# Mamba scan of a four-layer kernel: y moved into channel layout

## The chip, the cores and the metric

The kernel runs as one program on one core of a Trainium2 chip. Its time is the device time of one execution in microseconds, the median of the runs; the profile is one more execution, recorded by the hardware profiler. The engines named below are PE (matrix products, with PEld for its weight loads), DVE (vector), ACT (activations), POOL and SP (which issues the transfers).

## What is computed

Four sublayers on 1024 tokens of 512 channels, each x + layernorm(f(layernorm(x))): attention, a gated feed-forward, a Mamba2 layer and a LoRA layer. The change touches the Mamba2 layer alone: 128 heads of 64 channels in 8 groups, 2 batches of 512 tokens (the first two axes are flattened), chunks of 128 tokens.

```python
gate, xBC, dt = split(hidden @ in_proj_w.T)
xBC = silu(causal_conv(xBC, width 4));  x, B, C = split(xBC)
dt = clip(softplus(dt + dt_bias), 0.001, 100);  dA = dt * A
cs = cumsum(dA over the chunk)
xdt = x * dt
scores = (C . B) * where(l >= s, exp(cs[l] - cs[s]), 0)
Ydiag = scores @ xdt
states = B . (exp(cs[-1] - cs) * xdt);  state = state * exp(cs[-1]) + states
Yoff = exp(cs) * (C . state_before)
y = (Ydiag + Yoff + x * D) * silu(gate)
out = (y * rsqrt(mean(y^2 in the group) + eps) * norm_w) @ out_proj_w.T
```

## The kernel before

`four_layers` runs its phases one after the other, with a barrier between them. `mamba_steps_phase` computes dt and its cumulative sums for all heads and stores the parameters per group in DRAM. `mamba_groups_phase` (from line 1233) is the scan. It loops over the 8 groups of 16 heads; a group has, for each of the 2 batches, 18 projected tiles of 128 channels by 512 tokens (B, C, eight of x, eight gates) and 4 chunks of 128 tokens.

The order of the work is written out by hand: `one_batch(b)` (line 1352) gives one list of steps, and each engine runs through the whole list, does its own part of every step and waits on semaphores. What stands ahead of an instruction in the list stands ahead of it on its engine. The list of a batch first has the scan of its chunks among the gate projections, and then the outputs of its chunks among the projections of the next batch's B, C and x.

The steps are these. "in" (line 1830): twelve fp32r products of 512 columns for one tile, through helper `mm3` (lines 87 to 89, so these lines show in the profile), into one of two banks ps_a; the weights come by SP (`load_w`, line 1463), are split into a high part on ACT (line 1600) and a low part on POOL (line 1545), two tiles ahead. "tap" on ACT (line 1628) and "conv" on DVE (line 1697, three operations) make the convolution, "silu" on ACT finishes it. "turn_x" (line 1844) transposes a tile of x on PE into the bank ps_t, and "tok" on ACT (line 1647) copies it to x_tok, tokens on partitions. "front" and "front_2" make C.B (line 1854) and, by two bf16 products for four heads, the exponents in banks ps_l (lines 1866, 1868); ACT takes exp (line 1657), DVE multiplies by C.B (line 1713). "xdt" on DVE (line 1722) multiplies x by dt, and POOL makes xdd from it (line 1561). "middle" has the product of state and C ("off", line 1875, 512 columns), the diagonal product of 16 heads ("diag", line 1885: weights dec of 128 columns, 64 columns of xdt streamed) and the states ("st", line 1893); all three use the two banks ps_y, and DVE evicts them (lines 1732 to 1762), off with a multiplication by exp(cs) from par; POOL scales the state (line 1577) and prepares y = x * D ("skip", line 1569). y has tokens on partitions. "turn_y" (line 1906) transposes it back, eight blocks into ps_t and ps_out, and DVE multiplies by the gate (line 1768). "lo" makes the split of y (lines 1663, 1775) and squares it on ACT (line 1668). "back" (line 1909) is the output projection of a chunk, 24 products, and the sum of squares as eight products with a column of ones into ps_l (line 1923). "acc" adds it to the accumulator (lines 1781, 1582, 1786). "wo" splits the output weights (lines 1614, 1687) in the first batch of a group.

## Time and profile before

| | us |
|---|---|
| median of 3 runs | 3493.05 |
| lowest, highest | 3491.28, 3500.23 |
| span of the profiled execution | 3485.5 |
| of it the scan with its tail | about 1216 to 3368 |
| PE busy, whole span | 3161.4 |

The span reaches from the first to the last instruction of one execution. The page gives each engine's busy time; the table of stretches gives the same for parts of the span, with the granted clock of PE; the timeline gives single instructions, where the distance from one start to the next is what an operation of PE takes of it, since its products overlap; the groups by line give a mean duration and the idle time before.

### The profile page before, as it was taken

Reading aid. Unit: us, or ns where it says so; the run is one execution under the profiler, and the core shown is the slowest. Engines: PE = TensorE matmul, PEld = TensorE weight load, DVE = VectorE, ACT = ScalarE, POOL = GpSimd, SP = SyncE. Lnnn points to the kernel's source line nnn. Section 1 sums busy time; section 2 is a strip of 40 time slices with the busy share of each in tenths; the row PEclk is TensorE's granted clock in tenths of the full one; section 3 lists DMA queues with packets and bytes.
Section 4 is the critical chain, followed back from the end, with each engine's and each line's share of the span. In section 5 each row is a group of like instructions: output and inputs, shape, how many; then the busy total and the mean of one; then the engine's idle time right before and its main releaser. Section 6 shows DMA issues by size and latency. Waiting matters only on the chain. (4 is left out here: it accounts for less than half of the span.)

```text
span 3485.5 us, 50029 instructions
## 1 busy us (share of the span) xinstructions
PE 3161.4 (91%) x15852; PEld 2496.1 (72%) x15852; DVE 1876.4 (54%) x3703; ACT 1486.3 (43%) x2664; POOL 891.0 (26%) x682
## 2 busy tenths in 40 slices
PE   7999999999697499999999999999999999999957
PEld 5777877778586367777777777777777777777745
DVE  4556555555442265555556556556556555546532
ACT  4334333333351264454454454454454454544421
POOL 2111111110000042432332333332433433423310
PEclk9999999999798599999999999999999999999966
DMA  2101001000120221111111111111111111111001
GB/s 65 29 21 30 21 22 30 22 27 7 57 72 25 75 66 46 39 53 50 39 48 55 39 48 54 37 44 55 42 42 55 44 38 55 45 38 52 25 25 42
DMA packets 92098, 146.42 MB, mean 42 GB/s; under 512 B 23089, under 2 KB 23969, under 8 KB 91617
## 3 DMA queue, kind: packets, MB, share of 16 engines
q1 hardware_dynamic: 91856, 143.50, 14.1%
q8 instruction: 115, 1.88, 0.2%
q14 instruction: 127, 1.03, 0.1%
HBM read 136.38 MB, written 7.08 MB: 41 GB/s over the span
## 5 line engine op out<-in xcount | busy, mean ns | idle before, releaser
L1545 POOL TENSOR_TENSOR scan_w_lo<-scan_w_raw,scan_w_hi 128x512 fp32r<-128x512 f32 x288 | 399.7, 1388 | 791.9 <-ACT scan_w_hi L1600 791.9
L87 PE MATMUL scan_ps_a<-all_xnT_hi,scan_w_hi 128*128 128x512 f32 x1152 | 499.8, 434 | 46.9 <-DVE scan_cv L1697 27.1
L1697 DVE SCALAR_TENSOR_TENSOR scan_cv<-scan_ps_a,scan_conv,scan_cv 128x511 f32<-128x511 f32 (+2 forms) x480 | 359.0, 748 | 192.5 <-ACT scan_cv L1628 181.2
L88 PE MATMUL scan_ps_a<-all_xnT_lo,scan_w_hi 128*128 128x512 f32 x1152 | 458.9, 398 | 0.0
L89 PE MATMUL scan_ps_a<-all_xnT_hi,scan_w_lo 128*128 128x512 f32 x1152 | 458.1, 398 | 0.0
L1885 PEld LDWEIGHTS scan_ps_y<-scan_xdt,scan_dec 128*128 128x128 f32 x2048 | 257.2, 206 | 94.9 <-DVE scan_tmp L1732 57.4
L1885 PE MATMUL scan_ps_y<-scan_xdt,scan_dec 128*128 128x64 f32 x2048 | 268.4, 293 | 48.7 <-DVE scan_tmp L1732 26.5
L87 PEld LDWEIGHTS scan_ps_a<-all_xnT_hi,scan_w_hi 128*128 128x128 f32 x1152 | 223.7, 194 | 110.5 <-issue 55.1
L1713 DVE TENSOR_TENSOR scan_dec<-scan_dec,scan_cb 128x512 f32<-128x512 f32 x256 | 183.4, 757 | 212.7 <-ACT scan_dec L1657 211.8
L89 PEld LDWEIGHTS scan_ps_a<-all_xnT_hi,scan_w_lo 128*128 128x128 f32 x1152 | 222.0, 193 | 49.9
L88 PEld LDWEIGHTS scan_ps_a<-all_xnT_lo,scan_w_hi 128*128 128x128 f32 x1152 | 223.1, 194 | 42.4
L471 ACT ACTIVATE attn_prob<-attn_prob,attn_row_min 128x128 f32<-128x128 f32 (+3 forms) x256 | 144.2, 563 | 247.6 <-DVE attn_row_min L561 245.0
L1628 ACT ACTIVATE scan_cv<-scan_ps_a,scan_conv 128x512 f32<-128x512 f32 x160 | 123.7, 773 | 273.5 <-PE scan_ps_a L89 273.4
L87 PE MATMUL scan_ps_out<-scan_wo_hi,scan_yg_hi 128*128 128x512 f32 x512 | 209.9, 410 | 9.1 <-DVE scan_yg_lo L1775 9.1
L88 PE MATMUL scan_ps_out<-scan_wo_lo,scan_yg_hi 128*128 128x512 f32 x512 | 204.8, 400 | 0.0
L89 PE MATMUL scan_ps_out<-scan_wo_hi,scan_yg_lo 128*128 128x512 f32 x512 | 204.6, 400 | 0.0
L1600 ACT ACTIVATE scan_w_hi<-scan_w_raw 128x512 fp32r<-128x512 f32 x288 | 179.8, 625 | 22.6 <-DMA scan_w_raw<-in_m_w_in 22.6
L1657 ACT ACTIVATE scan_dec<-scan_ps_l 128x512 f32<-128x512 f32 x256 | 139.3, 596 | 65.2 <-PE scan_ps_l L1868 64.5
L1582 POOL TENSOR_TENSOR scan_rstd<-scan_ms,scan_half 128x1 f32<-128x1 f32 x64 | 35.2, 550 | 499.8 <-DVE scan_ms L1781 499.8
L1652 ACT ACTIVATE scan_cb<-scan_ps_l 128x128 f32<-128x128 f32 x64 | 17.7, 277 | 312.2 <-PE scan_ps_l L1854 312.2
L692 PE MATMUL attn_ps_o<-attn_probT,attn_val 128*128 128x512 f32 (+3 forms) x512 | 148.8, 433 | 0.7 <-DVE attn_probT L577 0.7
L422 POOL TENSOR_TENSOR attn_wo_lo<-attn_wo_raw,attn_wo_hi 128x512 fp32r<-128x512 f32 x32 | 41.2, 1287 | 412.0 <-ACT attn_wo_hi L500 412.0
(233 smaller groups left out, 7110.7 us busy)
## 6 DMA issues: line engine op xcount, KB each, us to landing
scan_w_raw<-in_m_w_in SPq DMA_DIRECT2D x288, 256.0 KB, 2.6
scan_wo_raw<-in_m_w_out SPq DMA_DIRECT2D x64, 256.0 KB, 2.7
attn_wq_raw<-in_w_qkv SPq DMA_DIRECT2D x48, 256.0 KB, 2.7
attn_wo_raw<-in_w_o SPq DMA_DIRECT2D x32, 256.0 KB, 2.8
all_acc<-in_w_gate_up SPq DMA_DIRECT2D x24, 256.0 KB, 2.7
m_cs_l<-cs_scratch SPq DMA_DIRECT2D x192, 4.0 KB
all_acc<-in_w_down SPq DMA_DIRECT2D x11, 256.0 KB, 2.7
first_x<-in_x SPq DMA_DIRECT2D x8, 256.0 KB, 4.8
```

The costliest lines, as they stand in the source:

```text
L87: pe.matmul(out, l_hi, r_hi, start=start, stop=False)
L88: pe.matmul(out, l_hi, r_lo, start=False, stop=False)
L89: return pe.matmul(out, l_lo, r_hi, start=False, stop=stop)
L471: act.activation(prob[:, q, 0:nk], prob[:, q, 0:nk], ACT.Exp, bias=row_min[:, q:q + 1], scale=-1.0, accum_out=row_sum[:, q:q + 1]).then_in ...
L692: mm = pe.matmul(ps_o[:, k * P:SEQ], val[:, b, k, :], probT[:, i % 2, k, k * P:SEQ], start=k == 0, stop=k == QT - 1)
L1545: pool.tensor_tensor(w_lo[w % RING][:, :, :], w_raw[w % RAW][:, :, :], f32(w_hi[w % RING][:, :, :]), ALU.subtract).then_inc(w_lo_done, 1)
L1600: act.activation(w_hi[w % RING][:, :, :], w_raw[w % RAW][:, :, :], ACT.Copy)\
L1628: act.activation(cv[n % 2][:, :], a_bank(n)[:, :], ACT.Identity, bias=conv_sb[:, n, CONV_K:CONV_K + 1], scale=conv_sb[:, n, CONV_K - 1:CON ...
L1657: act.activation(dec[:, 4 * q:4 * q + 4, :], ps_l[q % 2][:, :] .rearrange("p (h n) -> p h n", h=4), ACT.Exp).then_inc(l_exp, 1)
L1697: ins = dve.scalar_tensor_tensor(out=cv[n % 2][:, k:SEQ], in0=bank[:, 0:SEQ - k], scalar=conv_sb[:, n, CONV_K - 1 - k:CONV_K - k], in1=cv[ ...
L1713: dve.tensor_tensor(part, part, cb[:, :].rearrange("p (a n) -> p a n", a=1) .broadcast_to([P, 4, CHUNK]), ALU.mult).then_inc(m_done, 1)
L1885: mm = pe.matmul(bank[:, k * MP:(k + 1) * MP], dec[:, hh, :], xdt[:, hh * MP:(hh + 1) * MP], start=True, stop=True)
```

## The change

y is kept with channels on partitions, [128, 8 tiles, 128 tokens]. The diagonal product is transposed: xdt of one head (64 columns) is the weight, dec (128 columns) is streamed, and the outputs of two neighbouring heads go to the lower and the upper half of the partitions. The state product is transposed too: eight blocks of the state are the weights and 128 columns of C are streamed. exp(cs) is computed in the steps phase from the bank of cs, stored in DRAM and loaded for each chunk with a broadcast over 64 partitions (`load_ecs`); DVE multiplies off by it in place, POOL adds that to y. The y transposes, x_tok, xdd's own buffer and tmp are gone: "tok" of x is now a DVE multiplication of ps_t by dt straight into xdt for all four chunks, xdd is made in place on POOL after diag, and x * D is made on ACT from the channel layout ("xg"). C.B goes to ps_t and is copied by DVE. The squares are added up on POOL in three halving steps ("ssum"), and one product with ones (two passes) finishes them in ps_t ("ssq"). The buffers of cs are one in place of two. The order of the steps is written anew: `window_scan`, `window_in` and `stage` take the place of `one_batch`, `output`, `last_output` and `tile`. The core of the diff:

```diff
+        def stage(b, n):
+            got = []
+            if n < NCV:
+                got += [("in", b, n), ("split", b, n)]
+            if n >= 2:
+                got.append(("turn", b, n - 2))
+            if n < NCV:
+                got += [("tap", b, n), ("conv", b, n)]
+            if n >= 2:
+                got.append(("tok", b, n - 2))
+            if n >= 1:
+                got += [("silu", b, n - 1), ("xg", b, n - 1)]
+            return got
+        def window_in(b):
             nb = b + 1
+            return ([("hi", b, 1), ("lo", b, 1)] + stage(nb, 0)
+                    + [("out", b, 1), ("sq", b, 1), ("ssum", b, 1)] + stage(nb, 1)
+                    + [("ssq", b, 1), ("ms", b, 1), ("yg", b, 2), ("hi", b, 2), ("acc", b, 1), ("lo", b, 2)]
+                    + stage(nb, 2) + stage(nb, 3)
+                    + [("out", b, 2), ("sq", b, 2), ("ssum", b, 2), ("ecs", b, 3)] + stage(nb, 4)
+                    + [("ssq", b, 2), ("ms", b, 2), ("yg", b, 3), ("hi", b, 3), ("acc", b, 2), ("lo", b, 3)]
+                    + stage(nb, 5) + stage(nb, 6)
+                    + [("out", b, 3), ("sq", b, 3), ("ssum", b, 3)] + stage(nb, 7)
+                    + [("ssq", b, 3), ("ms", b, 3)] + stage(nb, 8) + [("acc", b, 3)] + stage(nb, 9))
+        def window_scan(b):
             def gates(n):
+            return ([("silu", b, 9), ("xg", b, 9)] + gates(0) + [("turn", b, 8), ("tok", b, 8)] + silus(0)
+                    + [("front", b, 0)] + gates(1) + [("turn", b, 9), ("tok", b, 9), ("front_2", b, 0)]
+                    + gates(2) + silus(1, 2) + wo(0, 1)
+                    + [("diag", b, 0), ("front", b, 1)] + gates(3) + [("front_2", b, 1), ("st", b, 0)] + silus(3)
+                    + gates(4) + silus(4) + wo(2, 3, 4)
+                    + [("diag", b, 1), ("front", b, 2), ("off", b, 1), ("front_2", b, 2), ("st", b, 1), ("ecs", b, 1)]
+                    + gates(5) + silus(5) + wo(5) + gates(6) + silus(6) + wo(6) + gates(7) + silus(7) + wo(7)
+                    + [("diag", b, 2), ("yg", b, 0), ("front", b, 3), ("hi", b, 0), ("off", b, 2), ("lo", b, 0),
+                       ("front_2", b, 3), ("st", b, 2), ("ecs", b, 2), ("sq", b, 0), ("ssum", b, 0), ("out", b, 0),
+                       ("yg", b, 1), ("ssq", b, 0), ("ms", b, 0), ("diag", b, 3), ("acc", b, 0), ("off", b, 3)])
...
+                def load_ecs(i, b, c):
+                    for f in range(2):
+                        sp.dma_start(ecs[f * MP:(f + 1) * MP, :, :],
+                                     m.ecs_dram.rearrange("(g t f) c l -> g f c t l", g=MG, f=2)
+                                     [ds(i + b // BATCH, 1), f, b % BATCH * QT + c].broadcast_to([MP, GT, CHUNK]))\
+                          .then_inc(ecs_loaded, 16)
...
+                                load_cs(i, cc + 1)
+                        elif step == "ecs":
+                            after = (b, n + 1) if n < QT - 1 else (b + 1, 1)
+                            if not (last and after[0] == BATCH):
+                                sp.wait_ge(yadd_done, i * (BATCH * NST) + b * NST + n)
+                                load_ecs(i, *after)
...
+                        elif step == "diag" and n < QT - 1:
+                            pool.wait_ge(ydiag_done, i * (2 * NC) + 2 * cc + 2 + AHEAD)
+                            pool.tensor_tensor(heads(xdt[:, n, :]), heads(xdt[:, n, :]), param(1, cc), ALU.mult)\
                                 .then_inc(xdd_done, 1)
+                        elif step == "off":
+                            if n < QT - 1:
+                                pool.wait_ge(yoff_done, i * (2 * BATCH * NST) + 2 * k + 2 + AHEAD)
+                                pool.wait_ge(y_free, i * NY + y_slots[cc - 1, "st", 1][1] + 1 + AHEAD)
+                                pool.tensor_tensor(heads(state[:, :]), heads(state[:, :]), param(2, cc), ALU.mult)\
+                                    .then_inc(scaled, 1)
+                            pool.wait_ge(y_free, i * NY + y_slots[cc, "off", 1][1] + 1 + AHEAD)
+                            pool.tensor_tensor(y_of(n)[:, :, :], y_of(n)[:, :, :], ecs[:, :, :], ALU.add)\
+                                .then_inc(yadd_done, 1)
+                        elif step == "ssum":
+                            flat = y_of(n)[:, :, :].rearrange("p t n -> p (t n)")
+                            at = 2 * (cc + 1)
+                            pool.wait_ge(sq_done, i * NC + cc + 1)
+                            pool.tensor_tensor(flat[:, 0:512], flat[:, 0:512], flat[:, 512:1024], ALU.add)\
+                                .then_inc(ssum_step, 1)
+                            pool.wait_ge(ssum_step, i * (2 * NC) + at - 1)
+                            pool.tensor_tensor(flat[:, 0:256], flat[:, 0:256], flat[:, 256:512], ALU.add)\
+                                .then_inc(ssum_step, 1)
+                            pool.wait_ge(ssum_step, i * (2 * NC) + at)
+                            pool.wait_ge(ssq_done, i * NC + cc + AHEAD)
+                            pool.tensor_tensor(ssum[:, :], flat[:, 0:128], flat[:, 128:256], ALU.add)\
+                                .then_inc(ssum_done, 1)
...
+                        elif step == "xg":
+                            act.wait_ge(silu_done, i * (BATCH * NCV) + b * NCV + n + 1 + AHEAD)
+                            act.activation(xg[:, n - IX_X, :], xs[n % 2][:, :], ACT.Copy,
+                                           scale=d_sb[:, n - IX_X:n - IX_X + 1]).then_inc(xg_done, 1)
...
+                        elif step == "tok" and n >= IX_X:
+                            t = n - IX_X
+                            dve.wait_ge(turn_done, i * (BATCH * NTK) + turned(b, n) + AHEAD)
+                            first = b % BATCH * QT
+                            dt = par[:, 0, first:first + QT, 2 * t:2 * t + 2].rearrange("p c (f a) -> p c f a", a=1)
+                            dve.tensor_tensor(xdt[:, :, t * P:(t + 1) * P].rearrange("p c (f n) -> p c f n", f=2),
+                                              ps_t[:, :].rearrange("p (c f n) -> p c f n", c=QT, f=2),
+                                              dt.broadcast_to([P, QT, 2, MP]), ALU.mult).then_inc(xdt_done, 1)
...
+                        elif step == "diag":
                             if n == 0:
+                                dve.wait_ge(xg_done, i * (BATCH * GT) + (b + 1) * GT + AHEAD)
+                            before = cc - Y_RING if n >= Y_RING else b * QT - (1 if n == 0 else QT - n)
+                            dve.wait_ge(ssum_done, i * NC + max(before + 1, 0) + AHEAD)
                             for h in range(2):
+                                dve.wait_ge(ydiag_done, i * (2 * NC) + 2 * cc + h + 1 + AHEAD)
+                                dve.tensor_tensor(y_of(n)[:, tiles_of(h), :], bank_tiles(ps_y[h]),
+                                                  xg[:, tiles_of(h), n * P:(n + 1) * P], ALU.add).then_inc(y_free, 1)
+                        elif step == "off":
+                            k = b * NST + n - 1
+                            dve.wait_ge(ecs_loaded, i * (32 * BATCH * NST) + (k + 1) * 32)
+                            for h in range(2):
+                                dve.wait_ge(yoff_done, i * (2 * BATCH * NST) + 2 * k + h + 1 + AHEAD)
+                                dve.tensor_tensor(ecs[:, tiles_of(h), :], bank_tiles(ps_y[h]),
+                                                  ecs[:, tiles_of(h), :], ALU.mult).then_inc(y_free, 1)
+                        elif step == "yg":
+                            dve.wait_ge(gate_done, i * (BATCH * GT) + (b + 1) * GT)
+                            if n:
+                                dve.wait_ge(yadd_done, i * (BATCH * NST) + b * NST + n)
+                            else:
+                                dve.wait_ge(y_free, i * NY + y_slots[cc, "diag", 1][1] + 1 + AHEAD)
+                            dve.tensor_tensor(y_of(n)[:, :, :], y_of(n)[:, :, :], gate[:, :, n * P:(n + 1) * P],
+                                              ALU.mult).then_inc(yg_done, 1)
...
+                    def free_t(user):
                         at = T_USERS[last].index(user)
                         if at >= 1:
                             step, b, n = T_USERS[last][at - 1]
+                            if step == "front":
+                                pe.wait_ge(cbm_done, i * NC + b * QT + n + 1)
+                            elif step == "ssq":
+                                pe.wait_ge(ms_done, i * NC + b * QT + n + 1)
+                            elif n == IX_B:
+                                pe.wait_ge(btok_done, i * BATCH + b + 1)
                             else:
+                                pe.wait_ge(xdt_done, i * (BATCH * GT) + b * GT + n - IX_X + 1)
                         return ps_t
...
+                        elif step == "diag":
+                            if n == 0:
+                                pe.wait_ge(xdt_done, i * (BATCH * GT) + (b + 1) * GT)
                             for h in range(2):
                                 bank = free_y(cc, "diag", h)
                                 for k in range(GHM // 2):
                                     hh = h * (GHM // 2) + k
                                     if hh % 4 == 0:
                                         pe.wait_ge(m_done, i * (NC * NQ) + cc * NQ + hh // 4 + 1 + AHEAD)
-                                    mm = pe.matmul(bank[:, k * MP:(k + 1) * MP], dec[:, hh, :],
-                                                   xdt[:, hh * MP:(hh + 1) * MP], start=True, stop=True)
+                                    mm = pe.matmul(bank[k % 2 * MP:(k % 2 + 1) * MP, k // 2 * P:(k // 2 + 1) * P],
+                                                   xdt[:, n, hh * MP:(hh + 1) * MP], dec[:, hh, :],
+                                                   start=True, stop=True)
                                 mm.then_inc(ydiag_done, 1)
+                        elif step == "off":
+                            pe.wait_ge(y_free, i * NY + y_slots[cc - 1, "st", 1][1] + 1 + AHEAD)
                             for h in range(2):
+                                bank = free_y(cc, "off", h)
                                 for t in range(GT // 2):
+                                    at = (h * GT // 2 + t) * P
+                                    mm = pe.matmul(bank[:, t * P:(t + 1) * P], state[:, at:at + P], c_ch[:, rows],
+                                                   start=True, stop=True)
+                                mm.then_inc(yoff_done, 1)
...
+                        elif step == "ssq":
+                            bank = free_t((step, b, n))
+                            pe.wait_ge(ssum_done, i * NC + cc + 1 + AHEAD)
+                            pe.matmul(bank[:, 0:1], ssum[:, :], ones[:, :], start=True, stop=True)\
+                              .then_inc(ssq_done, 1)
...
```

## Rows read from the trace of the kernel before

**Rows 1.** The page: busy us (share of the span), and one DMA queue (packets, MB, share).
```profile
PE 3161.4 (91%) x15852; PEld 2496.1 (72%) x15852; DVE 1876.4 (54%) x3703; ACT 1486.3 (43%) x2664; POOL 891.0 (26%) x682
...
q1 hardware_dynamic: 91856, 143.50, 14.1%
```
**Rows 2.** Stretches: the whole scan, then around falls of the clock.
```profile
core 0: us, PE busy (x) PEld busy (x) DVE busy (x) ACT busy (x) POOL busy (x), PEclk, DMA share, GB/s
1216.00:3303.00 2087.00, 1973.77 (x9946) 1531.16 (x9947) 1201.64 (x1634) 1004.32 (x1629) 721.23 (x491) 0.97 0.16 47
1519.50:1522.90 3.40, 1.54 (x14) 1.30 (x15) 0.91 (x2) 0.60 (x1) 0.55 (x1) 1.00 0.03 7
1522.90:1526.30 3.40, 3.40 (x11) 2.09 (x10) 0.16 (x1) 2.84 (x5) 0.00 (x0) 0.50 0.01 2
...
1584.40:1591.20 6.80, 6.80 (x27) 6.22 (x27) 4.66 (x6) 0.73 (x2) 0.86 (x1) 0.50 0.05 9
...
1314.70:1324.90 10.20, 9.42 (x38) 8.93 (x39) 6.63 (x10) 2.23 (x5) 1.27 (x1) 0.50 0.10 26
```
**Rows 3.** Timeline of PE: start us, duration us, operation.
```profile
1331.95 1.84 PE L1923 MATMUL scan_ps_l<-scan_ones,scan_yg 128*128 128x1 f32 x16
1333.65 0.48 PE L87 MATMUL scan_ps_a<-all_xnT_hi,scan_w_hi 128*128 128x512 f32 x1
1333.97 0.39 PE L88 MATMUL scan_ps_a<-all_xnT_lo,scan_w_hi 128*128 128x512 f32 x1
1334.20 0.40 PE L89 MATMUL scan_ps_a<-all_xnT_hi,scan_w_lo 128*128 128x512 f32 x1
...
1336.51 0.60 PE L1906 MATMUL scan_ps_t<-all_ident,scan_y 128*128 128x128 f32 x4
1336.94 0.60 PE L1906 MATMUL scan_ps_out<-all_ident,scan_y 128*128 128x128 f32 x4
1337.30 0.48 PE L87 MATMUL scan_ps_a<-all_xnT_hi,scan_w_hi 128*128 128x512 f32 x1
```
**Rows 4.** Timeline of PE: off, diag and st of one chunk.
```profile
1683.19 1.88 PE L1875 MATMUL scan_ps_y<-scan_state,scan_c_ch 128*128 128x512 f32 x4
1685.00 3.80 PE L1885 MATMUL scan_ps_y<-scan_xdt,scan_dec 128*128 128x64 f32 x32
1688.63 2.07 PE L1893 MATMUL scan_ps_y<-scan_xdd,scan_b_tok 128*128 128x512 f32 x4
1690.55 0.38 PE L1854 MATMUL scan_ps_l<-scan_c_ch,scan_b_ch 128*128 128x128 f32 x2
```
**Rows 5.** Timeline: from a projection's end (1508.40) to its conv; idle before, releaser.
```profile
1503.09 2.31 DVE L1697 SCALAR_TENSOR_TENSOR scan_cv<-scan_ps_a,scan_conv,scan_cv 128x511 f32<-128x511 f32 x3
...
1505.53 0.49 PE L87 MATMUL scan_ps_a<-all_xnT_hi,scan_w_hi 128*128 128x512 f32 x1 [1.57 <-DVE scan_cv L1697]
...
1508.40 0.60 PE L1844 MATMUL scan_ps_t<-all_ident,scan_xs 128*128 128x128 f32 x4
1508.68 0.78 ACT L1628 ACTIVATE scan_cv<-scan_ps_a,scan_conv 128x512 f32<-128x512 f32 x1 [0.94 <-PE scan_ps_a L89]
...
1509.49 2.32 DVE L1697 SCALAR_TENSOR_TENSOR scan_cv<-scan_ps_a,scan_conv,scan_cv 128x511 f32<-128x511 f32 x3 [0.41 <-ACT scan_cv L1628]
```
**Rows 6.** Groups by line: count, busy us, mean ns, idle before.
```profile
L1545 POOL TENSOR_TENSOR scan_w_lo<-scan_w_raw,scan_w_hi 128x512 fp32r<-128x512 f32 x288 | 399.7, 1388 | 791.9 <-ACT scan_w_hi L1600 791.9
L1561 POOL TENSOR_TENSOR scan_xdd<-scan_xdt,scan_par 128x1024 f32<-128x1024 f32 x48 | 96.8, 2017 | 123.3 <-DVE scan_xdt L1722 108.6 <-issue 14.7
L1657 ACT ACT_TABLE_LOAD x64 | 82.1, 1283 | 12.0 <-PE scan_ps_l L1868 7.0
L1620 ACT ACT_TABLE_LOAD x64 | 82.1, 1283 | 1.2
L1687 DVE SCALAR_TENSOR_TENSOR scan_wo_lo<-scan_wo_raw,scan_nw,scan_wo_hi 128x512 fp32r<-128x512 f32 x64 | 75.4, 1188 | 6.0 <-ACT scan_wo_hi L1614 6.0
L1732 DVE TENSOR_TENSOR scan_tmp<-scan_ps_y,scan_par 128x512 f32<-128x512 f32 x96 | 66.1, 689 | 25.8 <-PE scan_ps_y L1875 20.8
```
**Rows 7.** DMA issues: KB each, median us from issue to landing.
```profile
scan_w_raw<-in_m_w_in SPq DMA_DIRECT2D x288, 256.0 KB, 2.6
```

More of the change, by code:

```diff
@@ L1071 @@
 SEL_ROWS = 64 + 3 * GHM
+NPAR_K = 3
 BIG = 1e30
@@ L1291, in mamba_groups_phase @@
         par_loaded = s("par_loaded")
-        cs_loaded = [s(f"cs_loaded{i}") for i in range(2)]
+        cs_loaded = s("cs_loaded")
+        ecs_loaded = s("ecs_loaded")
         in_done = s("in_done")
@@ L1330, in mamba_groups_phase @@
         NQ = GHM // 4
-        NPAR = 3
+        NPAR_LOADS = 3
         CS_LOADS = 4
         LEAD = 2
-        def of_batch(b, steps):
-            return [(step, b, n) for step, n in steps
-                    if n >= 0 and not (step in ("turn_x", "tok") and n == IX_C)]
-        def tile(b, n):
-            return of_batch(b, [("in", n), ("tap", n - 1), ("split", n), ("conv", n - 1), ("tok", n - 3),
-                                ("silu", n - 2), ("turn_x", n - 2)])
-        def once(steps):
-            return list(dict.fromkeys(steps))
@@ L1402, in body_steps, with known @@
+        def known(steps):
+            return [x for x in steps if not ((x[0] in ("turn", "tok") and x[2] == IX_C)
+                                             or (x[0] == "xg" and x[2] < IX_X))]
+        BEFORE = [x for x in known(window_in(-1)) if x[1] == 0]
         def body_steps(last):
-            got = [x for b in range(BATCH) for x in one_batch(b)]
+            got = [x for b in range(BATCH) for x in known(window_scan(b) + window_in(b))]
             return [x for x in got if not (last and x[1] == BATCH)]
@@ L1408, in users_of_t @@
         def users_of_t(last):
-            return [x for x in BEFORE + body_steps(last) if x[0] in ("turn_x", "turn_y")]
+            return [x for x in BEFORE + body_steps(last) if x[0] in ("turn", "front", "ssq")]
         T_USERS = {last: users_of_t(last) for last in (False, True)}
```

428 lines of the change are left out of this document (154 added, 274 removed).

## The prediction

> **What bounds the kernel now.** I read the totals first [rows 1]: the matrix engine PE is busy 91% of the span and, its own weight loads apart, no engine above 54%. The reader should then look only at the stretch that the change touches, the scan, by the table of stretches [rows 2]: of its 2087.0 us PE is busy 1973.8, so it is idle 113.2 us in all; DVE, ACT and POOL are busy 58, 48 and 35%. In the scan a piece of PE work taken out shortens the run, and a wait put into PE's order lengthens it; work on another engine counts only through PE's waits. Busy time of PE counts overlapping matmuls, so I take costs from the distance between starts in the timeline. Every fp32 product is two passes there (32 for 16 heads); an fp32r product is one.
>
> **What leaves PE.** The sum of squares was 16 passes, 1.70 us from its start to the next work [rows 3]; two passes stay (0.21), so 1.49 us x 64 chunks = 95 us go. The eight transposes of y took 0.79 us [rows 3]: x 64 = 51 us. Together 146 us. The state product "off" takes 1.81 us as four passes over 512 columns [rows 4], 0.453 each; after it is 16 passes over 128 columns, 0.113 each by the same stream rate: 1.81 us again, nothing.
>
> **The diagonal product, the open cost.** Now 32 passes take 3.63 us [rows 4], 0.113 per pass. A pass that streams one column takes 0.106 (1.70 / 16) and one that streams 64 takes 0.113, so what paces them is the load of 128 weight columns, not the stream. After, a pass loads 64 columns (one head of xdt) and streams 128 (dec), and the outputs alternate between partitions 0 to 63 and 64 to 127. No row shows such a pass, so I bound it. If the half load sets the pace: 0.057 x 32 = 1.81 us. If the stream does: 0.113 x 32 = 3.63, unchanged; the stream rate of the off rows [rows 4] speaks for it. If load and stream add up: 0.170 x 32 = 5.44. I take the lower end, since neighbouring products write opposite halves of the output columns and need neither the same weights nor the same output. To it I add two changes of shape at 0.09 us, the excess of the first projection pass after small passes (0.32 against 0.23 [rows 3]): 2.0 us. That saves 1.63 x 64 = 104 us, and it is a choice: the pace the rows show directly is the middle value.
> The Trainium skill (TensorEngine Tiling (Array Packing), Key Properties) says that tiles of different columns load and multiply in parallel, but also that a change of tiling mode drains the engine. No run here shows either. As an estimate from that page and the rows, a drain costs a pass's own 0.38 less its 0.11 of pace, 0.27 us, twice in 64 chunks: 35 us in place of my 12, and the time would be 3420.
>
> **What PE newly waits for.** The bank ps_t now serves the x transposes ("turn"), the C.B product ("front") and the sum of squares ("ssq"), and for x it is freed by DVE, whose "tok" stands behind that stage's "conv". I walk the two batches' 16 windows with durations of rows. From the end of a projection: 0.28 us to the tap, 0.78 tap, 0.03, 2.32 conv [rows 5], 0.69 tok (taken as the same shape, the eviction with par [rows 6]), 0.13 until PE goes on (the conv that ended at 1505.40, 1503.09 + 2.31, released PE at 1505.53 [rows 5]): 4.2 us. At ssq of chunks 2 and 3, PE comes there 0.43 us after the projection, straight from the turn (0.43, the start of one turn of four to the next [rows 3]), and has nothing else in order: 3.8 us of wait, twice in a batch. Fifteen of the 16 batches have a following one to project: 30 x 3.8 = 114 us.
> Where two stages follow directly (5 to 6, 8 to 9, 9 to the gates, and before front 0) PE comes after 0.43 + 2.86 = 3.29 us and waits 0.9, or 1.5 where yg, acc and lo stood before that conv on DVE: about 4.2 us. Turn 0 waits 0.7 for ms behind a conv, out 2 waits 0.75 for lo: 5.6 us x 15 = 85. In the scan part st 1 and st 2 wait for DVE to evict off from the same two banks (1.0, 0.8) and out 0 for yg, hi and lo in row (0.3): 2.1 x 16 = 34. Together 233 us against the 113 of now: 120 more. With the short diag PE also arrives earlier at off 1 of each group's first batch, where DVE has three wo pieces of 1.19 us [rows 6] ahead of the eviction: 2.6 x 8 = 21.
>
> **What other work hides.** All of it lies beside PE. POOL in a batch: 18 splits at 1.39, eight passes over 1024 elements (xdd, state and the new y adds) at 2.0 [rows 6], four sums of squares that I put at 2.5 each (1.4 + 0.7 + 0.4, by halves of the split): about 51 of 125 us. Its splits run two tiles ahead; the longest hold-up, ms 0 and off 3 before the first split of a window, ends when PE still has out 1 and in 1 to do (8 us). If that cover went, each projection would start late by what is over. ACT loses the cb copy and the copies of x and gains xg of the same size; DVE gains eight tok of 0.69 and loses xdt, the tmp pairs and their adds. Exp and gates alternate as before, four times in a batch, so the table loads stay (64 and 64 [rows 6]). The ecs loads: SP waits for yadd ahead of a weight load that is wanted four tiles later. Each is 1024 packets of 512 B, 64 per DMA engine; at the mean packet of all, 0.141 x 16 x 3485 / 91856 = 0.086 us [rows 1], 5.5 us and some 2.6 to land [rows 7], against the 15 us from one off to the next. The single cs buffer is refilled under diag and a projection. In the steps phase one exponent moves from PE's product to the cs bank: within 2 us. In the tail each of the last outputs waits for yg, hi and lo in one piece; with no projections to fill in this is 1 us more for two of them: nothing.
>
> **The clock.** After a stretch in which PE was half idle and did diag passes the granted clock fell to 0.50, the 1.2 GHz level, for 3.4 and 6.8 us, once for 10.2 [rows 2]; the whole scan has 0.97, so (1 - 0.97) x 2087 = 63 us of clock are lost. Those stretches had waits before diag and ssq, which go or shrink; the 30 waits of 3.8 us come. If each is followed by 3.4 to 6.8 us at half clock, 1.7 to 3.4 us are lost: 51 to 102, mean 77: 14 more than now, with bounds of -12 and +39; at 10.2 each, +90.
>
> **Sum.** The profiled span is 3485.5 us; the median of the runs, 3493.05, lies 7.5 above, which I carry over. 3485.5 - 146 - 104 + 120 + 21 + 14 = 3390.5, and with 7.5, 3398: I say 3397.
>
> **Rivals.** (a) The diagonal product keeps 0.113 a pass, so the change does not shorten it: 3397 + 104 + 12 - 21 = 3492, no change. For it: the stream rate of off and st [rows 4]. Against: nothing else in these passes is shared. Freed PE time then goes almost wholly into the ps_t waits. (b) Slower: the 64-column load is not hidden behind the neighbour's stream, 0.170 a pass: 3492 + 64 x 32 x 0.057 = 3609. It makes the kernel slower from 0.119 a pass up, if the waits are as I walked them. Against: loads of 128 columns are hidden at this pace today [rows 4]. (c) The long waits bring the 10.2 us of half clock each: 3397 + 76 = 3473.
>
> **How the numbers follow.** Forecast 0.45, (a) 0.32, (b) 0.13, (c) and other mishaps of the walk 0.10. Less than 0.3% (about 10 us) can't be told from no change. The walk is good to some 2 us a batch, 30 us: the forecast alone spans 3345 to 3440, (a) 3460 to 3525. The range takes both, 3345 to 3525, and leaves (b) out. Faster: 0.42 of the forecast, 0.12 of (a), 0.05 of (c): 0.59. The same: 0.02 and 0.10: 0.12. Slower: 0.29.
>
> **What would show it.** In the profile after: no y transposes, two ssq passes a chunk; diag from start to the next work at 2.0 us (forecast), 3.6 (a) or 5.4 (b); off at 1.8. PE's idle in the scan near 250 us, most of it before ssq and turn, ended by DVE's xdt in groups of 3.8 and 0.9 us. If ssq does not wait for xdt, the walk is wrong; if PE waits for w_lo, off or ecs, an order on POOL or SP that I took as hidden is not.

## The result: 0.8% slower, where 2.8% faster was forecast

The changed kernel takes 3525.3 us (median of 4 runs, 3521.6 to 3528.6) beside 3492.2 for the kernel before on the same chip: a ratio of 1.0079, with a 95% interval of 1.0052 to 1.0105. That is slower, by more than 0.3%. The forecast was 3397, and its range ended at 3525. The profiled span grew from 3485.5 to 3524.4 us.

First the page of the changed kernel (busy us and share of the span; then a DMA queue), to be held against [rows 1]:

```profile
PE 2978.8 (85%) x15016; PEld 2325.4 (66%) x15016; DVE 1877.0 (53%) x3605; ACT 1476.3 (42%) x2470; POOL 1116.8 (32%) x858
...
q1 hardware_dynamic: 142688, 168.12, 17.2%
```

And its scan in the table of stretches, columns as in [rows 2], to be held against the first stretch there:

```profile
1216.00:3340.00 2124.00, 1789.34 (x9085) 1360.14 (x9084) 1191.75 (x1535) 992.59 (x1437) 923.00 (x650) 0.91 0.21 57
```

PE is busy 183 us less than before, although its clock is lower, 0.91 in the scan in place of 0.97. So the work did leave PE; what grew is its idle time and the time at half clock. Next the timeline of PE for one chunk's diag and the next step, the counterpart of [rows 4]:

```profile
1554.40 0.39 PE L89 MATMUL scan_ps_a<-all_xnT_hi,scan_w_lo 128*128 128x512 f32 x1
1554.72 1.97 PE L1875 MATMUL scan_ps_y<-scan_dec,scan_xdt 128*64 128x128 f32 x32
1556.62 0.49 PE L1854 MATMUL scan_ps_t<-scan_c_ch,scan_b_ch 128*128 128x128 f32 x2
```

From the start of diag to the next work it is 1.90 us, where it took 3.63: the step that the forecast called its open cost came out within 0.1 us. Then PE's waits in the scan (what it waited for: us in total, times, longest):

```profile
PE scan_ps_t L1907 <- DVE scan_xdt L1722: 101.9, 30, 3.5
PE scan_ps_y L1885 <- DVE scan_y L1745: 90.1, 16, 8.8
PE scan_ps_l L1862 <- ACT scan_dec L1670: 29.5, 7, 6.7
PE scan_ps_y L1893 <- DVE scan_ecs L1752: 29.5, 8, 4.1
PE scan_ps_t L1848 <- DVE scan_xdt L1722: 21.0, 33, 0.7
PE scan_ps_a L87 <- issue: 21.0, 6, 4.0
PE scan_ps_out L87 <- DVE scan_yg_lo L1776: 15.6, 12, 2.6
PE scan_ps_t L1854 <- DVE scan_xdt L1722: 12.7, 16, 0.9
PE scan_ps_t L1848 <- DVE scan_ms L1781: 5.8, 15, 0.4
```

The first line is the wait ahead of the sum of squares, forecast as 30 x 3.8 = 114 us. The second, off behind the eviction of diag, was forecast as 21 us at off 1, and the third, the decay quads (the products for the exponents) behind ACT's exp, as nothing. Of the second the trace has eight waits at off 1, 3.7 to 4.0 us each, 31 in all, and eight at off 2, 5.9 to 8.8 us each, 59 in all. The 21.0 us put down to "issue" stand at the turn of the loop over the groups; the profile names nothing that ended them.

**Where the time went.** For each trace I add up, over all records of PE from the scan's first to its last, three things: the gaps longer than 0.06 us (idle); half of the time at 0.50 of the clock outside these gaps (lost to the clock); and the rest, which is PE's work at full clock.

| us | length of the scan | idle | lost to the clock | work |
|---|---|---|---|---|
| before | 2148.7 | 125.1 | 76.8 | 1946.7 |
| changed | 2193.3 | 348.5 | 155.5 | 1689.3 |
| difference | +44.6 | +223.4 | +78.7 | -257.4 |
| forecast | -95 | +141 | +14 | -250 |

The work was forecast to 7 us. The idle time was missed by 82 us and the clock by 65.

**One place where both go wrong.** Timeline of the changed kernel in a group's first batch (SP's DMA issues, ACT, DVE, PE; in brackets the idle time before and who ended it):

```profile
1570.52 1.49 SPq L1472 DMA_DIRECT2D scan_ecs<-ecs_scratch  x2
1572.26 1.16 SPq L1454 DMA_DIRECT2D scan_w_raw<-in_m_w_in  x1
...
1583.69 0.63 ACT L1607 ACTIVATE scan_w_hi<-scan_w_raw 128x512 fp32r<-128x512 f32 x1 [9.00 <-DMA scan_w_raw<-in_m_w_in]
...
1584.71 0.71 ACT L1622 ACTIVATE scan_wo_hi<-scan_wo_raw,scan_nw 128x512 fp32r<-128x512 f32 x1
1585.45 0.76 DVE L1695 SCALAR_TENSOR_TENSOR scan_wo_lo<-scan_wo_raw,scan_nw,scan_wo_hi 128x512 fp32r<-128x512 f32 x1 [9.98 <-ACT scan_wo_hi L1622]
1586.14 1.27 DVE L1745 TENSOR_TENSOR scan_y<-scan_ps_y,scan_xg 128x512 f32<-128x512 f32 x2
1586.87 3.35 PE L1885 MATMUL scan_ps_y<-scan_c_ch,scan_state 128*128 128x128 f32 x14 [7.51 <-DVE scan_y L1745]
```

The table of stretches has the granted clock around the end of that wait, 0.50, the 1.2 GHz level:

```profile
1582.00:1592.20 10.20, 5.33 (x21) 4.36 (x22) 6.62 (x10) 5.75 (x8) 4.96 (x3) 0.50 0.33 110
```

Read the timeline from the bottom. PE's off 2 waits 7.5 us for the eviction of diag 2; that stands on DVE behind a piece of the output weights, which waits for ACT; ACT waits 9.0 us for a weight tile; and the tile, issued at 1572.26, is used only at 1583.69, 11.4 us later, since it sits in the queue behind the two loads of exps issued just ahead of it; by the trace it landed at 1583.67. The tile's usual time to land is the 2.6 us of [rows 7]. The DMA issues of the changed kernel show the load of exps itself (KB, median us to landing, each of the two loads from its own issue; from the first issue to the second landing it is 10.4 us in the median):

```profile
scan_w_raw<-in_m_w_in SPq DMA_DIRECT2D x288, 256.0 KB, 2.6
scan_ecs<-ecs_scratch SPq DMA_DIRECT2D x96, 256.0 KB, 8.8
```

### The profile page after: what moved, and what is told of

Its sections match the earlier page's. It is cut to its first block and busy times, and to the rows that moved or that the text cites. A ratio compares the mean times of both kernels' runs of the same rounds, so it can differ in the third digit from the quotient of the medians.

```text
span 3524.4 us, 48188 instructions
## 1 busy us (share of the span) xinstructions
PE 2978.8 (85%) x15016; PEld 2325.4 (66%) x15016; DVE 1877.0 (53%) x3605; ACT 1476.3 (42%) x2470; POOL 1116.8 (32%) x858
## 5 line engine op out<-in xcount | busy, mean ns | idle before, releaser
L87 PE MATMUL scan_ps_a<-all_xnT_hi,scan_w_hi 128*128 128x512 f32 x1152 | 512.2, 445 | 44.2 <-issue 21.0
L88 PE MATMUL scan_ps_a<-all_xnT_lo,scan_w_hi 128*128 128x512 f32 x1152 | 475.7, 413 | 0.0
L89 PE MATMUL scan_ps_a<-all_xnT_hi,scan_w_lo 128*128 128x512 f32 x1152 | 475.1, 412 | 0.0
L1736 DVE TENSOR_TENSOR scan_dec<-scan_dec,scan_cbm 128x512 f32<-128x512 f32 x256 | 292.3, 1184 | 63.0 <-ACT scan_dec L1670 59.4
L87 PE MATMUL scan_ps_out<-scan_wo_hi,scan_yg_hi 128*128 128x512 f32 x512 | 221.2, 432 | 28.1 <-DVE scan_yg_lo L1776 26.4
L1885 PE MATMUL scan_ps_y<-scan_c_ch,scan_state 128*128 128x128 f32 x768 | 123.3, 327 | 90.3 <-DVE scan_y L1745 90.1
L1885 PEld LDWEIGHTS scan_ps_y<-scan_c_ch,scan_state 128*128 128x128 f32 x768 | 115.9, 236 | 104.2 <-DVE scan_y L1745 101.8
L1569 POOL TENSOR_TENSOR scan_y<-scan_y,scan_ecs 128x1024 f32<-128x1024 f32 x48 | 151.5, 3156 | 101.6 <-DVE scan_ecs L1752 101.6
L1589 POOL TENSOR_TENSOR scan_rstd<-scan_ms,scan_half 128x1 f32<-128x1 f32 x64 | 64.9, 1014 | 304.0 <-DVE scan_ms L1781 304.0
L1675 ACT ACTIVATE scan_yg_hi<-scan_y 128x1024 fp32r<-128x1024 f32 x64 | 67.8, 1059 | 209.1 <-DVE scan_y L1772 152.3
```

Of the source, the lines that this page charges most:

```text
L87: pe.matmul(out, l_hi, r_hi, start=start, stop=False)
L88: pe.matmul(out, l_hi, r_lo, start=False, stop=False)
L89: return pe.matmul(out, l_lo, r_hi, start=False, stop=stop)
L1569: pool.tensor_tensor(y_of(n)[:, :, :], y_of(n)[:, :, :], ecs[:, :, :], ALU.add)\
L1736: dve.tensor_tensor(part, part, cbm[:, :].rearrange("p (a n) -> p a n", a=1) .broadcast_to([P, 4, CHUNK]), ALU.mult).then_inc(m_done, 1)
L1885: mm = pe.matmul(bank[:, t * P:(t + 1) * P], state[:, at:at + P], c_ch[:, rows], start=True, stop=True)
```

## The experiments

Three of PE's waits had a cause that could be named: the conv ahead of "tok", the load of exps ahead of the weights, the pieces of the output weights ahead of the evictions. Each was taken away alone, then all three together. Ratios below are to the kernel before; 0.01 is 35 us, and the kernel before was measured again beside each set. One ratio is good to about 0.003 and the difference of two to about 0.004, some 15 us. The changed kernel stands at 1.0079.

**1. tok before tap and conv.**

```diff
-            if n < NCV:
-                got += [("tap", b, n), ("conv", b, n)]
             if n >= 2:
                 got.append(("tok", b, n - 2))
+            if n < NCV:
+                got += [("tap", b, n), ("conv", b, n)]
```

> In each stage of the input window the scaling of x by dt (tok) comes before tap and conv instead of behind conv; nothing else is changed. Theory (the walk): the 30 waits of about 3.4 us ahead of the sum of squares come from DVE's conv standing before the tok that frees the shared bank. With tok first, PE waits for turn, 0.69 us of tok and about 0.3 us of hand-over: about 1 us each. 30 x 2.4 = 72 us, some 15 us more at the turns, and 20 to 40 us of half clock that follow these waits: 3400 to 3440. Rival: conv, now later by tok and by the wait for the turn, takes the place of tok as what PE waits for (the projection two tiles on needs its bank), and less than 20 us are gained: above 3505.

Measured: 3357.9 us, ratio 0.9612 (0.9581 to 0.9642), some 163 us less than the changed kernel, and below the theory's range. PE's wait ahead of the sum of squares:

```profile
PE scan_ps_t L1907 <- DVE scan_xdt L1722: 24.1, 30, 0.9
```

It was 101.9 and is 24.1 us. By the sums over PE's records idle time fell by 99 us (348.5 to 249.3) and the loss to the clock by 73 (155.5 to 82.6). The rival is out. What the expectation missed is the clock: if all of the 73 us are put down to the 30 waits, each cost 3.4 us itself and 2.4 us behind it (run 7 measures this without the other waits that got shorter here).

**2. The exps in 4 KB pieces.**

```diff
-                sp.dma_start(m.ecs_dram, ecs[:, :, :]).then_inc(stored, 16)
+                for j in range(MG):
+                    sp.dma_start(m.ecs_dram[j].rearrange("f c t l -> t f c l"), ecs[j * GHM:(j + 1) * GHM, :, :])\
+                      .then_inc(stored, 16)
...
-            ecs_dram = nc.dram_tensor("ecs_scratch", [MH, TT, CHUNK], F32, kind="Internal").ap()
+            ecs_dram = nc.dram_tensor("ecs_scratch", [MG, 2, TT, GT, CHUNK], F32, kind="Internal").ap()
```

> The scratch that holds the exps of the sums is laid out so that the eight rows which one partition reads lie side by side (4 KB in one piece instead of eight of 512 B); bytes, order and waits of the loads stay. Theory: the loads of exps (8.8 us to land) sit in the queue ahead of the next weight tile, ACT then waits for that tile (149 us in all, up to 15.6), and what stands behind on ACT and DVE (gates, the last output-weight piece, the exp of the decay, the eviction of diag) is late: PE's 7.5 us ahead of off 2 in each group's first batch, 4.3 us ahead of the decay quads and 4.1 us ahead of st in the second. With 4 KB pieces the load lands in 3 to 5 us, ACT's wait for the weights falls below 50 us, and some 90 us of PE's waits and 20 us of half clock go: 3400 to 3440. Rival 1: what is slow is that 64 partitions read the same rows, not the size of the piece: the load still takes 8 us or more and the time stays within 10 us of 3525. Rival 2: the load is fast, but the late engine was held by the output-weight pieces: below 30 us gained.

Measured: 3414.2 us, ratio 0.9761 (0.9723 to 0.9798), 111 us less than the changed kernel: the theory's range. Its DMA issues:

```profile
scan_ecs<-ecs_scratch SPq DMA_DIRECT2D x96, 256.0 KB, 4.0
```

ACT's wait for the weight tiles in the scan, and PE's waits ahead of st and off:

```profile
ACT scan_w_hi L1608 <- DMA scan_w_raw<-in_m_w_in: 32.5, 15, 3.7
...
PE scan_ps_y L1894 <- DVE scan_ecs L1753: 49.2, 16, 3.4
PE scan_ps_y L1886 <- DVE scan_y L1746: 35.1, 12, 4.0
```

The load lands in 4.0 us, so it was the 512 B piece that was slow and not the reading of one row for 64 partitions: rival 1 is out, and rival 2 as well. ACT's wait for weight tiles fell (in the scan of the changed kernel it is 128.7 us), off 2 hardly waits, and the decay quads' 29.5 us are gone. What is left on off are mainly the 3.9 us ahead of off 1. St rose from 29.5 to 49.2; that the late off had covered this wait is the likely reason.

**3. The pieces of the output weights spread out.**

```diff
-                    + gates(2) + silus(1, 2) + wo(0, 1)
+                    + gates(2) + silus(1, 2) + wo(3)
...
-                    + gates(4) + silus(4) + wo(2, 3, 4)
+                    + gates(4) + silus(4)
...
-                    + gates(5) + silus(5) + wo(5) + gates(6) + silus(6) + wo(6) + gates(7) + silus(7) + wo(7)
+                    + gates(5) + silus(5) + wo(6) + gates(6) + silus(6) + wo(7) + gates(7) + silus(7)
```

The other pieces follow gates 0 and 1, the second half of front 0, st 0 and st 1.

> The eight pieces of the output weights are split one at a time, and none just before the eviction of diag 1 or diag 2; nothing else is changed. Theory: PE's 3.9 us ahead of off 1 and 7.5 us ahead of off 2 in each group's first batch (90 us in all) come from the pieces that stand ahead of these evictions on DVE, each of which waits for a load and for ACT. Without them off waits 1 us or less: 75 us and about 15 us of half clock go: 3430 to 3450. Rival: ACT, not the pieces, was late (held by a weight tile that waits behind the load of exps); then the exp of the decay is as late as before, the wait moves from off 2 to the decay quads or to diag 3, and less than 40 us go: above 3485.

Measured: 3486.0 us, ratio 0.9972 (0.9954 to 0.9990), 37 us less than the changed kernel. That is the rival's figure, and the waits of PE and ACT say why:

```profile
PE scan_ps_y L1885 <- DVE scan_y L1745: 47.0, 8, 7.3
...
ACT scan_wo_hi L1622 <- DMA scan_wo_raw<-in_m_w_out: 71.7, 8, 10.4
```

Of the 16 waits ahead of off, the eight at off 1 (31 us) went. The eight at off 2 stayed, with 47.0 us in place of 59: there ACT was waiting for a load behind the exps, now one of the output weights. St rose from 29.5 to 47.6 us and took part of the gain back. So off 1 was late from the pieces (two buffers, so the third piece waits for a load after the first is used) and off 2 mostly from the queue: run 2 took the second away and run 3 the first.

**4. The three together.** The edits are those above.

> The three changes before together. Theory: the time lost against the forecast lies in three chains of waits and in the half clock that follows them; together 72 + 15 + 75 + 65 us of waits and 60 to 100 us of half clock go: 3200 to 3300, faster than the kernel before by 5 to 8%. PE's idle in the scan falls from 335 to about 130 us, the granted clock rises from 0.914 to 0.94 or more. Rival: the engines share something else (VectorE's multiply of the decay runs at 1184 ns where it took 757 before, the y add on POOL at 3156 ns): what is taken out at one place comes back at another, and the sum of the three is under half of the single gains: above 3400.

Measured: 3204.6 us, ratio 0.9176 (0.9145 to 0.9207). The single gains were 163, 111 and 37, together 311; the three at once gain 0.0903, 316 us. They add up, so the rival is out. Something does come back, ahead of st (29.5 to 58.5 us), but it came back in the single runs too. By the sums over PE's records the scan is 1865.0 us: idle 133.8, lost to the clock 43.1, work 1688.1. Idle time is about that of the kernel before (125.1), the loss to the clock is lower than there (76.8), and what left PE shows in the time. PE's longest waits in the scan are now:

```profile
PE scan_ps_y L1894 <- DVE scan_ecs L1753: 58.5, 17, 4.1
PE scan_ps_t L1908 <- DVE scan_xdt L1723: 24.1, 30, 0.9
```

**5. Why is diag fast?** The forecast took the low price of diag since neighbours write opposite halves of the output. Base is run 4.

```diff
-                                for k in range(GHM // 2):
+                                for k in (0, 2, 4, 6, 1, 3, 5, 7):
```

All waits for dec of a bank (eight heads) stand ahead of its first product here.

> Set against the kernel with all three repairs (3204.6 us), in which diag takes 1.90 us a chunk. The 16 products of diag are put in another order: in each bank first the four heads that go to partitions 0 to 63, then the four that go to 64 to 127. Loads, columns, results and waits stay, only the neighbours now write the same half. Theory (as forecast: neighbours in opposite halves run side by side): side by side only 3 of the 15 neighbours are left, and diag goes back to 0.102 to 0.113 a pass, 3.2 to 3.6 us a chunk; 64 x 1.3 to 1.7 = 85 to 110 us: 3290 to 3315. Rival: the half load of weights alone sets the pace, whatever half is written: diag stays at 1.9 us and the time at 3205.

Measured: 3247.2 us, ratio 0.9285 (0.9254 to 0.9316), 38 us more than run 4, by the ratios. Diag takes 2.50 us a chunk, as this timeline of PE shows (1527.40 to 1529.90):

```profile
1527.40 2.57 PE L1875 MATMUL scan_ps_y<-scan_dec,scan_xdt 128*64 128x128 f32 x32
1529.90 0.38 PE L1855 MATMUL scan_ps_t<-scan_c_ch,scan_b_ch 128*128 128x128 f32 x1
```

0.60 us x 64 = 38 us, all of the difference. It is neither theory's figure. Why it lies between them shows in the number of PE's passes in the first 0.48 us of diag: in the kernel before, in this run and in the changed kernel (from the table of stretches, diag's passes alone):

```profile
1685.00:1685.48 0.48, 0.48 (x4) 1.00 0.00 0
1527.40:1527.88 0.48, 0.48 (x4) 1.00 0.70 213
1554.72:1555.20 0.48, 0.48 (x8) 1.00 0.00 0
```

The 64-column load was already there in this run, and yet no more passes start than before, as long as neighbours write the same half: they start 0.109 us apart, beside 0.113 before. In the usual order passes start in pairs, 0.007 us apart and then 0.10: two halves side by side, each at 0.109. In the middle of each bank of this run passes start 0.05 to 0.06 apart. These starts can be read as two rows, each 0.109 apart, the upper half having begun before the lower half's eight passes were done (the profile does not name the half, so this is a reading of the starts). So the new order took away only part of the overlap, and the theory's full 1.3 to 1.7 us did not come. Of the 1.73 us that diag lost, the smaller load, with the longer stream beside it, alone gives (0.113 - 0.109) x 32 = 0.13 us; the rest comes from two halves working side by side. The rival is out.

**6. The adds to y from POOL to VectorE.** Base is run 4; the add stands behind st on DVE.

```diff
-                            pool.tensor_tensor(y_of(n)[:, :, :], y_of(n)[:, :, :], ecs[:, :, :], ALU.add)\
-                                .then_inc(yadd_done, 1)
...
+                        elif step == "add":
+                            dve.wait_ge(y_free, i * NY + y_slots[cc, "off", 1][1] + 1 + AHEAD)
+                            dve.tensor_tensor(y_of(n)[:, :, :], y_of(n)[:, :, :], ecs[:, :, :], ALU.add)\
+                                .then_inc(yadd_done, 1)
```

> Set against the kernel with all three repairs (3204.6 us), in which the multiply of the decay on VectorE takes 1249 ns in the mean: 684 where POOL does nothing beside it, some 2100 where POOL works all the time. The 48 adds to y (3139 ns each on POOL) go to VectorE, behind st. Theory: POOL's passes slow VectorE's where both operands lie in SBUF, and that costs PE little, since most of these multiplies are not on the path: the mean falls to 850 to 1050 ns, st still waits for off (POOL's multiply of xdt is beside the multiplies there), and the time is 3180 to 3200. Rival: the contention sets the time of the waits ahead of st (58 us in all) and of half clock: 3130 to 3160. Other rival: the adds make VectorE late for off or diag 3: above 3215.

Measured: 3238.4 us, ratio 0.9260 (0.9231 to 0.9290), 29 us more than run 4, the other rival. The groups by line show that the multiply of the decay did get shorter, as the theory said (1239 ns in the same stretch of run 4):

```profile
L1734 DVE TENSOR_TENSOR scan_dec<-scan_dec,scan_cbm 128x512 f32<-128x512 f32 x244 | 224.0, 960 | 61.8 <-ACT scan_dec L1668 58.8
```

PE's wait ahead of st did not:

```profile
PE scan_ps_y L1895 <- DVE scan_ecs L1750: 62.8, 16, 4.2
```

It was 58.5 in run 4. PE's idle time rose by 20 us (of it 8 ahead of out, 5 ahead of off) and the loss to the clock by 8. So taking the adds off POOL wins nothing: they make the multiplies shorter, but then stand in VectorE's own order. What the contention of the two engines costs PE apart from that is not shown, and why idle time rose at each of these places is open.

**7. Useless work in place of the waits.** Base is the changed kernel.

```diff
                         elif step == "ssq":
+                            if n >= 2:
+                                for k in range(15):
+                                    pe.matmul(ps_l[0][:, :], m.ident_bf[:, :], m.mask[:, :], start=True, stop=True)
```

> The changed kernel (3525 us) with 15 bf16 passes of no use (0.22 us each at full clock, 3.3 us in all) ahead of the sum of squares of chunks 2 and 3 of every batch, into a bank that is free there: PE does useless work where it waited 3.4 us, 30 times. Theory: these waits cost twice, once as idle time (102 us) and once since the granted clock falls behind each (tok first took 99 us of idle and 73 us of half clock out). With the filler the idle time is only replaced, but the clock stays up: 50 to 75 us go, 3450 to 3475. Rival: the clock falls for what PE does in the stages around (small passes), not for the idle time: it falls as before, and the time is 3525 or, where the filler itself runs at half clock (6.4 us in place of 3.4), up to 3615.

Measured: 3470.1 us, ratio 0.9914 (0.9880 to 0.9948): 58 us less than the changed kernel, with more work on PE. By the sums over PE's records work rose by 109.3 us (30 x 3.64), idle time fell by 104.0 and the loss to the clock by 64.0, which is 2.1 us for each wait. The same place in both traces, first the changed kernel, then this one:

```profile
1514.66 0.59 PE L1907 MATMUL scan_ps_t<-scan_ones,scan_ssum 128*128 128x1 f32 x2 [3.38 <-DVE scan_xdt L1722]
1515.11 0.77 PE L87 MATMUL scan_ps_a<-all_xnT_hi,scan_w_hi 128*128 128x512 f32 x1
1515.68 0.63 PE L88 MATMUL scan_ps_a<-all_xnT_lo,scan_w_hi 128*128 128x512 f32 x1
1516.11 0.63 PE L89 MATMUL scan_ps_a<-all_xnT_hi,scan_w_lo 128*128 128x512 f32 x1
```

```profile
1512.47 0.38 PE L1910 MATMUL scan_ps_t<-scan_ones,scan_ssum 128*128 128x1 f32 x2
1512.72 0.48 PE L87 MATMUL scan_ps_a<-all_xnT_hi,scan_w_hi 128*128 128x512 f32 x1
1513.04 0.39 PE L88 MATMUL scan_ps_a<-all_xnT_lo,scan_w_hi 128*128 128x512 f32 x1
1513.26 0.39 PE L89 MATMUL scan_ps_a<-all_xnT_hi,scan_w_lo 128*128 128x512 f32 x1
```

Behind the wait the projection's passes start 0.43 us apart; behind the filler 0.22 to 0.23. The granted clock, from the table of stretches, is 0.50, the 1.2 GHz level, in the changed kernel from 0.9 us before the end of the wait (first line), and 1.00 behind the filler (second line):

```profile
1513.80:1520.60 6.80, 5.94 (x16) 4.68 (x17) 0.96 (x3) 0.00 (x0) 1.79 (x2) 0.50 0.15 41
1512.40:1520.00 7.60, 6.82 (x34) 5.46 (x34) 3.56 (x7) 3.62 (x6) 3.08 (x3) 1.00 0.14 36
```

So the clock fell for the idle time, and not for the small passes around it, which are the same in both.

**8. The decay's multiplies behind off.** Base is run 4; DVE leaves its two multiplies out of "front" and does all four in "front_2".

```diff
-                                dve.wait_ge(cbm_done, i * NC + cc + 1)
-                            for q in quads(step):
+                                continue
+                            dve.wait_ge(cbm_done, i * NC + cc + 1)
+                            for q in range(NQ):
```

> Set against the kernel with all three repairs (3204.6 us). VectorE does all four multiplies of the decay behind its eviction of off instead of two ahead of it. Theory: PE's longest wait that is left, 3.3 to 4.1 us ahead of st (58 us in all, 16 times), comes from these two multiplies (4.3 us with POOL beside them) ahead of the eviction that frees the banks for st; without them the wait falls below 1 us: 40 to 55 us and some 10 to 20 us of half clock go: 3135 to 3160. Rival: diag 3 needs those products next, and the wait goes there or to out 0: within 10 us of 3205.

Measured: 3172.2 us, ratio 0.9069 (0.9039 to 0.9099), 37 us less than run 4 and 9.3% less than the kernel before. PE's waits ahead of off, out and st in the scan:

```profile
PE scan_ps_y L1887 <- DVE scan_y L1747: 15.2, 24, 2.2
...
PE scan_ps_out L87 <- DVE scan_yg_lo L1778: 10.3, 15, 3.9
PE scan_ps_y L1895 <- DVE scan_ecs L1754: 9.7, 8, 1.4
```

St fell from 58.5 to 9.7 us; some 38 of that came back, most of it ahead of off, out and the projections that wait for conv, so idle time fell only from 133.8 to 123.0. The larger part came from the clock: the loss went from 43.1 to 15.8 us, with short waits in many places in place of a long one; that the shortness is the reason was not tested. The rival was partly right on where the wait goes and wrong on the time.

## Why the prediction was wrong

- **What leaves PE: right.** 146 us for sums of squares and transposes and 104 for diag were forecast, 250 in all; the sums over PE's records give 257. Diag is 1.90 us beside [rows 4]'s 3.63, and (3.63 - 1.90) x 64 = 111. Rivals (a) and (b) are out. The reason given for the low price, neighbours in opposite halves, holds: run 5 leaves 0.13 of the 1.73 us to the smaller load. The figure was reached by another way, though: the forecast took 0.057 us a pass as the price of a half load, and it is half of 0.109 because two passes run at once. That the two agree is luck. The Trainium skill's rule (TensorEngine Tiling (Array Packing), Key Properties) that a change of tiling drains the engine would, by the estimate there, have added 0.27 us at each end. That estimate is too high: its 0.38 us is the row of two passes, and one takes 0.27 in the trace of the kernel before, which leaves 0.16. Here the first pass of diag starts 0.32 us after the last of the projection (1554.40 to 1554.72 above), 0.09 more than the projection's own pace, and no more is seen.
- **The sum of squares: right.** 114 us forecast, 101.9 measured, 30 times, with the cause that was named; run 1 removed it.
- **Turns, ms, lo and out 0: too high.** 85 and 16 x 0.3 = 5 us were forecast, 21.0 + 12.7 + 5.8 + 15.6 = 55 measured.
- **St: right in size, by luck.** 1.8 x 16 = 29 us were forecast, 29.5 measured, but as 8 waits of up to 4.1 us. The forecast had only the eviction of off; run 8 shows that the decay's multiplies ahead of it make the wait long. And part of it was hidden, for with the queue mended (run 2) it is 49.2.
- **Off: the failed step, with the loads of exps.** 21 us were forecast for the pieces of the output weights at off 1; there the eight waits took 31, and run 3 removed them (the forecast counted three passes on DVE and not the load that the third piece waits for once a buffer is free). The 59 us at off 2 and the 29.5 us at the decay quads were forecast as nothing. That is 99 us above the forecast at off and quads, more than the whole 82 us by which the idle time was missed (the terms above that were too high give part of it back). The sentence that failed is "SP waits for yadd ahead of a weight load that is wanted four tiles later": it weighed the load of exps against its own next use (8 us against 15) and the wait on SP against the tile's use, but not the time that the tile then spends in the queue behind 512 KB in 512 B pieces. The two loads together were forecast as 5.5 + 2.6 = 8.1 us and took 10.4; who stands behind them was not asked. Run 2 prices this at 111 us, beside the 128 between forecast and result.
- **The clock: 14 us forecast, 79 measured.** This is the second term that failed. The price of one wait was sound (1.7 to 3.4 us forecast, 2.1 by run 7). What failed is the balance: the forecast let the 63 us of now go, since the waits behind them "go or shrink", and put the 77 of the new waits in their place. Run 1, without the long waits ahead of the sum of squares, still loses 82.6, as the kernel before did (76.8). So a loss as large as that of now stayed, and the 64 to 73 of the sum of squares came on top. New waits stand behind it: in the trace of the changed kernel a fall to 0.50 begins in or just behind each of the 16 waits at off, and 25 of the 30 at the sum of squares. Rival (c) had nearly this size, 76 us above the forecast, with falls of 10.2 us behind each long wait as its reason; of the 66 falls in the scan 10 are that long, and their mean is 5.8 us beside 6.0 of the 26 falls before, so it was the number of falls and not their length.
- **Contention on DVE and POOL** was not in the forecast. Run 6 shows that moving the adds away from POOL doesn't win time; its price is open.

So the sum was: work 7 us better than forecast, idle time 82 worse, clock 65 worse: 140 us in the scan. The rest of the span gave 6 back, and the span came out 134 us above its forecast (3524.4 beside 3390.5).

## What to carry to other kernels

A new load is priced by what stands behind it in its queue, not only by its own deadline: follow the next tile in that queue to the engine that waits for it, and on to what that engine would have done next. When PE is the bound, a wait of 3.4 us cost about 5.5 here with the half clock behind it, so moving one small step ahead of a long one on the engine that frees a shared bank (tok before conv) was worth 163 us, beside some 257 us of PE work that the whole change saved. The change that looked like a loss was worth 8% once two orders and one layout were mended, and 9% with a third order: look at the waits before undoing the work.

## What the runs showed of the hardware

Halves of the output columns: passes that write the same half start 0.109 us apart, with 64 weight columns as with 128 (0.113); passes that write opposite halves run two at a time, and 32 of them take 1.90 us in place of 3.63 (run 5 and the changed kernel).

Pieces of 512 B: the same 256 KB landed in 8.8 us by 512 B pieces and in 4.0 by 4 KB pieces, with the same sources read for 64 partitions (run 2).

VectorE and POOL: the multiply of the decay, both of whose inputs lie in SBUF, takes 0.69 us alone and up to 2.9 beside POOL, while evictions with one input in PSUM keep their 0.69. Timeline of the changed kernel, two multiplies without and two with POOL beside them:

```profile
1562.73 1.29 DVE L1736 TENSOR_TENSOR scan_dec<-scan_dec,scan_cbm 128x512 f32<-128x512 f32 x2
1564.05 0.69 DVE L1752 TENSOR_TENSOR scan_ecs<-scan_ps_y,scan_ecs 128x512 f32<-128x512 f32 x1
...
1565.63 1.90 POOL L1566 TENSOR_TENSOR scan_state<-scan_state,scan_par 128x1024 f32<-128x1024 f32 x1 [6.39 <-PE scan_ps_y L1885]
1566.47 4.43 DVE L1736 TENSOR_TENSOR scan_dec<-scan_dec,scan_cbm 128x512 f32<-128x512 f32 x2 [0.37 <-ACT scan_dec L1670]
1567.49 2.85 POOL L1569 TENSOR_TENSOR scan_y<-scan_y,scan_ecs 128x1024 f32<-128x1024 f32 x1
```

Two multiplies take 1.29 us in the one case and 4.43 in the other. The Trainium skill (SBUF — State Buffer, SBUF: two separate sides) says that a VectorE operation with two SBUF inputs and a GpSimd operation that reads SBUF exclude each other for the whole instruction; the trace agrees, with up to 2.2 us added to one multiply, about the length of one POOL pass here (1.9 to 2.9).

The clock: the granted clock fell to 0.50 in a wait of PE ahead of the sum of squares and stayed at 1.00 where PE did useless passes in its place; such passes in place of 30 waits made the run 58 us shorter (run 7).
